# Two conditional layers and a routed expert layer on one core: reordering the switch from the first layer to the expert blocks, and the routing of the third pair of batches

## The chip, the cores and the metric

The kernel runs on one core of a Trainium2 chip. A core has five engines with queues of their own: TensorE (PE in the profile) for matmuls, VectorE (DVE), ScalarE (ACT), GpSimd (POOL) and SyncE (SP), which only issues DMAs here. The engines meet at semaphores. The metric is the device time of one execution in microseconds.

## What is computed

`x` holds 8 batches of 256 tokens of 256 values. The reference, cut down to its shape:

```python
# L0_cond: a shared gated FFN and one picked by the batch's label, mixed by a small gate
share = (gelu(x @ sWi0) * (x @ sWi1)) @ sWo
own   = (gelu(x @ Wi0[label]) * (x @ Wi1[label])) @ Wo[label]
w     = softmax(relu(concat(own[:, 0], share[:, 0]) @ g0) @ g1)
y     = own * w[0] + share * w[1]
# L0_ffn: layer norm, router, top 2 of 8 experts for each token
xn    = layernorm(y) * gamma + beta
probs = softmax(clip(xn @ router_w.T))
for e in range(8):
    gate, up = split((xn * dense_gate[:, e]) @ gate_up_w[e].T)
    out += (silu(gate) * up) @ down_w[e].T
x = x + (y + out)
# L1_cond (a small adapter and layer norm) and L1_ffn (a quantised FFN) follow
```

## The kernel before, in words

The program has three stages. **The conditional layer** (`cond_pe`, `cond_dve`, `cond_act`, `cond_pool`, `cond_sp`) runs over the 8 batches `i`, each in 8 pairs `p` of hidden chunks. Around the matmuls of batch `i` it does the gate, the norm and the routing of batch `i - 1`. **The expert blocks** (`moe_*`) come next: the tokens are sorted by expert into 39 blocks of 128 rows. A row's place is worked out for two batches at a time (a pair of batches `n`, four in all): `route_dve` with its steps "probs", "first", "second" and "place" picks the two experts of each token, TensorE adds up how many rows come before ("prefix") and in all ("count"), and POOL writes the places to DRAM with 8 indirect DMAs for each pair (`scatter_places`, line 499). `table_dve` ("read", "counts", "blocks") then says which expert and which rows each block has. This is done in three phases: blocks 0 to 8 after four batches, blocks 9 to 16 after six, blocks 17 to 38 after all eight. SP loads the table's entries (line 321) after the blocks of the phase are known and all places are written, and POOL gathers the rows of a block by its entry (`gather_shown`, line 1093).

**One block** on TensorE is `gate_up` (12 matmuls, lines 1375 to 1377), any extra steps (`STEPS_IN`), `transpose_x` of the next block's rows (line 1362), `down` of the block before (12 matmuls, lines 1398 to 1400), and `transpose_h` (line 1385). ACT does silu (line 1169), the high half of the next block's rows (`split_x`, line 1157), the result of the block before (`emit`, line 1164), and the high half of the hidden values (line 1180). DVE does the product (line 1253), the low half of the rows (line 1238), whatever `between(j)` holds, and the low half of the hidden values (line 1262), for which `down` waits. The first 18 blocks (`SHOWN`) are written out, so that `between`, `STEPS_IN` and the ifs of POOL and ACT can place the leftovers of the conditional layer in them: the gate, norm and routing of the last batch, and the routing of the third and fourth pairs. From block 18 on the blocks are loops without such extras.

Every engine runs its queue in order, so the order written in `between`, `STEPS_IN`, `block` and the loop of POOL is the schedule. At the switch between the stages, ACT's queue reads: the last `hid_hl`, `normalise` of batch 6 (line 571), a small silu that brings its table load (line 633), the first rows' split (line 1157), `move_out` of the last batch's expert half (line 565), then silu of block 0. TensorE has transposed the first rows just before the last `down` of the conditional layer (`first_rows`).

The places and counts of all pairs lie in one PSUM bank, `pR`, which also holds the gate's values of the last batch (`columns`, `hidden`):

```python
pP, pC = pR[:, 256:256 + GE], pR[:, 256 + GE:256 + GE + E]
...
if step == "prefix":
    pe.wait_ge(mask_done, g + 1)
    pe.wait_ge(dlt_done, min(2 * g + 4, NB))
```

so that the third pair's prefix waits until the last batch's gate has been read (`dlt_done`).

## Time and profile before

| | us |
|---|---|
| median of 3 executions | 596.22 (596.17, 596.22, 599.38) |
| profiled execution | 598.88 |
| its span | 597.1 |
| TensorE busy | 549.8 (92%) |
| DVE busy | 425.2 (71%) |
| ACT busy | 304.4 (51%) |
| POOL busy | 225.9 (38%) |
| mean granted clock of TensorE | 0.964 |

The span runs from the first to the last instruction of the profiled execution. 1.78 us of its time lie around the span, and the execution took 2.66 us more than the median. The granted clock is 1.00 where TensorE runs at 2.4 GHz and 0.50 where it runs at 1.2 GHz. The conditional layer ends at about 289 us of the span, the blocks at about 496 us.

### The profile page before, as it was taken

What the parts mean: (1) busy time and instruction counts of PE and PEld (TensorE: products, weight loads), DVE (VectorE), ACT (ScalarE), POOL (GpSimd) and SP (SyncE); (2) the same over time, 40 slices, a digit from 0 to 9 for tenths busy, and PEclk for the clock granted to TensorE, in tenths of its full rate; (3) what the DMA queues carried; (4) which work ended last, traced back from release to release, by engine and by line L of the source; (5) the groups of instructions that cost most, each with busy time, mean ns of one, the idle gap of its engine ahead of it and who ended that gap; (6) DMA issues with size and microseconds to landing.
All of it is one profiled execution on the core that took longest, in us unless ns stands there. A gap on an engine that the chain in (4) does not pass through costs nothing.

```text
span 597.1 us, 12477 instructions
## 1 busy us (share of the span) xinstructions
PE 549.8 (92%) x4082; PEld 408.5 (68%) x4083; DVE 425.2 (71%) x831; ACT 304.4 (51%) x470; POOL 225.9 (38%) x279
## 2 busy tenths in 40 slices
PE   7899999999998999989699779998999998988991
PEld 4788888888897888868366546665666664643371
DVE  2979988887989889998378545544446662988693
ACT  4857664656555564645444323443333333678380
POOL 2000131505035550555536484744445541830022
PEclk9999999999999999989799988999999999999687
DMA  7995246273544526443310171226332214400003
GB/s 251 315 327 204 76 149 218 78 227 139 168 164 159 184 80 220 142 143 90 89 36 20 46 247 38 56 65 203 80 89 62 63 45 159 141 0 1 1 22 120
DMA packets 58659, 73.36 MB, mean 123 GB/s; under 512 B 15796, under 2 KB 48948, under 8 KB 58612
## 3 DMA queue, kind: packets, MB, share of 16 engines
q1 hardware_dynamic: 53844, 62.42, 32.6%
q0 software_dynamic: 4768, 10.30, 5.6%
q8 instruction: 31, 0.51, 0.3%
q14 instruction: 16, 0.13, 0.1%
HBM read 60.94 MB, written 11.76 MB: 122 GB/s over the span
## 4 chain that ended last, share of the span: by engine, by line
PE 54%; DVE 16%; issue 11%; POOL 9%; ACT 6%; DMA 2%; SPq 0%; POOLq 0%; ACTq 0%; DVEq 0%
PE psum_half L1375 5%; PE psum_half L1376 5%; PE psum_half L1377 5%; PE psum_half L916 4%; PE psum_half L918 4%; PE psum_half L917 4%; DVE ffn_area L820 3%; PE psum_half L1398 3%; PE psum_half L1400 3%; PE psum_half L1399 3%; PE psum_half L1385 2%; DVE moe_area L820 2%; DVE hid_hl L810 2%; DVE hid L802 2%; PE psum_half L939 2%
## 5 line engine op out<-in xcount | busy, mean ns | idle before, releaser
L916 PE MATMUL psum_half<-xt_area,ffn_area 128*128 128x256 f16 x512 | 139.5, 273 | 1.9 <-DVE ffn_area L787 1.4
L918 PE MATMUL psum_half<-xt_area,ffn_area 128*128 128x256 f16 x512 | 139.6, 273 | 0.0
L917 PE MATMUL psum_half<-xt_area,ffn_area 128*128 128x256 f16 x512 | 139.5, 273 | 0.0
L939 PE MATMUL psum_half<-ffn_area,hid_hl 128*128 128x256 f16 x256 | 70.3, 275 | 5.7 <-ACT E_out L565 5.6
L602 ACT ACTIVATE gelu_g<-psum_half 128x512 f32<-128x512 f32 x64 | 37.9, 592 | 73.4 <-PE psum_half L918 73.3
L942 PE MATMUL psum_half<-ffn_area,hid_hl 128*128 128x256 f16 x256 | 70.4, 275 | 0.0
L941 PE MATMUL psum_half<-ffn_area,hid_hl 128*128 128x256 f16 x256 | 70.4, 275 | 0.0
L1375 PE MATMUL psum_half<-moe_area,ffn_area 128*128 x156 | 60.7, 389 | 6.0 <-DVE ffn_area L1238 4.9
L820 DVE SCALAR_TENSOR_TENSOR ffn_area<-stage,ffn_area 128x1024 f16<-128x1024 f32 x46 | 60.8, 1338 | 3.0 <-ACT ffn_area L615 2.3
L1376 PE MATMUL psum_half<-moe_area,ffn_area 128*128 x156 | 60.7, 389 | 0.0
L1377 PE MATMUL psum_half<-moe_area,ffn_area 128*128 x156 | 60.5, 388 | 0.0
L1253 DVE SCALAR_TENSOR_TENSOR hid<-psum_half,book,gelu_g 128x512 f32<-128x512 f32 x39 | 29.3, 750 | 42.5 <-PE psum_half L1377 42.5
L802 DVE SCALAR_TENSOR_TENSOR hid<-psum_half,gelu_g 128x512 f32<-128x512 f32 x64 | 44.1, 689 | 20.5 <-ACT gelu_g L602 18.4
L916 PEld LDWEIGHTS psum_half<-xt_area,ffn_area 128*128 128x128 f16 x512 | 50.6, 99 | 8.3 <-DVE ffn_area L787 1.7
L917 PEld LDWEIGHTS psum_half<-xt_area,ffn_area 128*128 128x128 f16 x512 | 50.1, 98 | 6.5
L619 ACT ACTIVATE hid_hl<-hid 128x512 f16<-128x512 f32 x64 | 39.9, 624 | 27.9 <-DVE hid L802 27.0
L918 PEld LDWEIGHTS psum_half<-xt_area,ffn_area 128*128 128x128 f16 x512 | 50.1, 98 | 5.8
L459 POOL TENSOR_TENSOR tiny<-tiny 128x2 f32<-128x2 f32 x8 | 5.7, 714 | 124.3 <-DVE tiny L652 124.3
L810 DVE TENSOR_TENSOR hid_hl<-hid,hid_hl 128x512 f16<-128x512 f32 x64 | 43.8, 685 | 7.4 <-ACT hid_hl L619 7.4
L1398 PE MATMUL psum_half<-moe_area,hid_hl 128*128 x156 | 43.7, 280 | 4.8 <-DVE hid_hl L1262 4.7
L615 ACT ACTIVATE ffn_area<-stage 128x1024 f16<-128x1024 f32 x46 | 47.3, 1048 | 0.0
L1400 PE MATMUL psum_half<-moe_area,hid_hl 128*128 x156 | 43.7, 280 | 0.0
(257 smaller groups left out, 1157.7 us busy)
## 6 DMA issues: line engine op xcount, KB each, us to landing
stage<-in_Wi SPq DMA_DIRECT2D x16, 1024.0 KB, 4.9
stage<-in_guT SPq DMA_DIRECT2D x8, 1024.0 KB, 5.8
stage<-in_Wo SPq DMA_DIRECT2D x7, 1024.0 KB, 6.4
ffn_area<-moe_rows SPq DMA_DIRECT2D x16, 256.0 KB, 4.5
xt_area<-in_dnT SPq DMA_DIRECT2D x6, 512.0 KB, 7.2
xb_sb<-in_x SPq DMA_DIRECT2D x8, 256.0 KB, 2.8
residual_rows<-xb_sb SPq DMA_DIRECT2D x8, 256.0 KB, 7.2
xn_rows<-XN SPq DMA_DIRECT2D x8, 256.0 KB, 7.5
```

The source lines that it names most:

```text
L820: nc.vector.scalar_tensor_tensor(flat3(lo), src, scale, flat3(hi), ALU.mult, ALU.subtract).then_inc(conv_lo, 1)
L916: nc.tensor.matmul(o, wh[:, k, f], XTh[:, k, tok], start=(k == 0), stop=False)
L917: nc.tensor.matmul(o, wh[:, k, f], XTl[:, k, tok], start=False, stop=False)
L918: last = nc.tensor.matmul(o, wl[:, k, f], XTh[:, k, tok], start=False, stop=(k == KD - 1))
L939: nc.tensor.matmul(pD[:, t, 0:D], hh, woh[:, f, :], start=(p % PAIRS == 0 and c == 0), stop=False)
L941: nc.tensor.matmul(pD[:, t, 0:D], hh, wol[:, f, :], start=False, stop=False)
L942: last = nc.tensor.matmul(pD[:, t, 0:D], hl, woh[:, f, :], start=False, stop=(p % PAIRS == PAIRS - 1 and c == 1))
L1375: nc.tensor.matmul(bank[:, :], xgT[:, 0, k, :], wh, start=(k == 0), stop=False)
L1376: nc.tensor.matmul(bank[:, :], xgT[:, 1, k, :], wh, start=False, stop=False)
L1377: last = nc.tensor.matmul(bank[:, :], xgT[:, 0, k, :], wl, start=False, stop=(k == KD - 1))
L1398: nc.tensor.matmul(o, hT[:, 0, k, :], wh, start=(k == 0), stop=False)
L1400: last = nc.tensor.matmul(o, hT[:, 0, k, :], wl, start=False, stop=(k == KE - 1))
```

## The change

- ACT does the first rows' split and `move_out` right after the conditional layer's last `hid_hl`; the silu table load and `normalise` of batch 6 come behind them.
- DVE does "probs" and "first" of the third pair (`n` = 2) ahead of block 0, "second" in block 0, "place" in block 1 (before: ahead of and in blocks 0, 2, 3). The gate of the last batch stays in blocks 1 to 4, behind these steps. `table_dve` of phase 1 moves from blocks 4, 5, 7 to blocks 1, 2, 3.
- The places and counts of the third and fourth pairs get columns of another bank, `halves[1][:, 1, :]`, so their "prefix" and "count" wait for the gate's reads no more. "place" waits for `count_done` too.
- TensorE's extra steps move accordingly: "prefix" 2 and "count" 1 from block 3 to 1, "transpose" and "logits" of batch 6 from blocks 0 and 1 to 2 and 3, those of batch 7 from 7 and 8 to 6 and 7, "prefix" 3 and "count" 2 from 11 to 10.
- POOL writes the third pair's places in blocks 1 to 3 (before: block 3, around the norm's root), the root moves to block 4, the second `route_power` from block 8 to 7, and the fourth pair's places are written in blocks 10 and 11 (before: 11).

```diff
-        pP, pC = pR[:, 256:256 + GE], pR[:, 256 + GE:256 + GE + E]
+        pP, pC = [[bank[:, 256 + lo:256 + hi] for bank in (pR, halves[1][:, 1, :])] for lo, hi in ((0, GE), (GE, GE + E))]
...
-                    if p == 7 and not first:
+                    if p == 7 and not first and not (isinstance(i, int) and i == NB - 1):
                         normalise(act, i - 1)
...
             iteration(NB - 1)
-            nc.scalar.activation(tiny[:, 52:53], ones[:, 0:1], ACT.Silu)
...
             if step == "place":
                 dve.wait_ge(prefix_done, n + 1)
+                if n > 1:
+                    dve.wait_ge(count_done, n)
...
             if step == "prefix":
                 pe.wait_ge(mask_done, g + 1)
-                pe.wait_ge(dlt_done, min(2 * g + 4, NB))
+                if g < 2:
+                    pe.wait_ge(dlt_done, 2 * g + 4)
...
             if step == "count":
                 pe.wait_ge(mask_done, g + 2)
-                pe.wait_ge(dlt_done, min(2 * g + 6, NB))
+                if g == 0:
+                    pe.wait_ge(dlt_done, 6)
...
             for j in range(SHOWN):
                 if j + UNR + 1 < SHOWN + UNR:
                     gather_shown(j + UNR + 1)
+                if j == 1:
+                    place_rows(pool, 2)
+                    scatter_places(range(0, 3))
                 if j == 2:
                     gate_power(pool, g)
+                    scatter_places(range(3, 6))
                 if j == 3:
-                    place_rows(pool, 2)
-                    scatter_places(range(0, 5))
+                    scatter_places(range(6, GA))
+                if j == 4:
                     pool.wait_ge(bn_done, NB)
                     lk(nc.gpsimd.tensor_tensor(vpe, mv[:, :, 1], eps2, ALU.add))
                     nc.gpsimd.tensor_tensor(rstd, vpe, mhalf, ALU.pow).then_inc(rstd_done, 1)
-                    scatter_places(range(5, GA))
                 if j == 6:
                     route_power(pool, g - 1)
-                if j == 8:
+                if j == 7:
                     route_power(pool, g)
+                if j == 10:
+                    place_rows(pool, 3)
+                    scatter_places(range(0, 4))
                 if j == 11:
-                    place_rows(pool, 3)
-                    scatter_places(range(0, GA))
+                    scatter_places(range(4, GA))
...
-                if isinstance(j, int) and j == 0:
+                if isinstance(j, int) and j == 2:
                     turned_out(act, NB - 2)
-                if isinstance(j, int) and j == 7:
+                if isinstance(j, int) and j == 6:
                     turned_out(act, NB - 1)
...
             split_x(0)
             act.wait_ge(y_done, NB - 1)
             move_out(act, E_out, NB * NP)
+            nc.scalar.activation(tiny[:, 52:53], ones[:, 0:1], ACT.Silu)
+            normalise(act, NB - 2)
...
             g = NB - 1
+            route_dve(dve, "probs", 2, rl)
+            route_dve(dve, "first", 2, rl)
...
             def between(j):
                 if j == 0:
-                    route_dve(dve, "probs", 2, rl)
-                    route_dve(dve, "first", 2, rl)
+                    route_dve(dve, "second", 2, rl)
                 if j == 1:
+                    route_dve(dve, "place", 2, rl)
+                    table_dve(dve, "read", 1, tl)
                     gate_dve(dve, held, 1, g, gl)
                 if j == 2:
+                    table_dve(dve, "counts", 1, tl)
                     gate_dve(dve, held, 2, g, gl)
-                    route_dve(dve, "second", 2, rl)
                 if j == 3:
-                    route_dve(dve, "place", 2, rl)
+                    table_dve(dve, "blocks", 1, tl)
                     gate_dve(dve, held, 3, g, gl)
                     gate_dve(dve, held, 4, g, gl)
                 if j == 4:
                     gate_dve(dve, held, 5, g, gl)
                     logits_dve(dve, g - 1, rl)
-                    table_dve(dve, "read", 1, tl)
                 if j == 5:
                     add_last_residual()
-                    table_dve(dve, "counts", 1, tl)
-                if j == 6:
                     finish_rows()
                 if j == 7:
-                    table_dve(dve, "blocks", 1, tl)
+                    logits_dve(dve, g, rl)
                 if j == 8:
-                    logits_dve(dve, g, rl)
-                if j == 9:
                     route_dve(dve, "probs", 3, rl)
                     route_dve(dve, "first", 3, rl)
...
-        STEPS_IN = {0: [("columns", NB - 1), ("transpose", NB - 2)], 1: [("logits", NB - 2)], 2: [("hidden", NB - 1)],
-                    3: [("count", 1), ("prefix", 2)], 7: [("transpose", NB - 1)], 8: [("logits", NB - 1)],
-                    11: [("count", 2), ("prefix", 3)]}
+        STEPS_IN = {0: [("columns", NB - 1)], 1: [("prefix", 2), ("count", 1)], 2: [("hidden", NB - 1), ("transpose", NB - 2)],
+                    3: [("logits", NB - 2)], 6: [("transpose", NB - 1)], 7: [("logits", NB - 1)],
+                    10: [("prefix", 3), ("count", 2)]}
```

## Rows read from the trace of the kernel before

**Rows 1.** Stretches: length, busy (count) PE, PEld, DVE, ACT, POOL; clock, DMA, GB/s.

```profile
289.20:367.14 77.94, 65.78 (x391) 41.26 (x392) 42.88 (x135) 27.35 (x54) 42.22 (x42) 0.89 0.27 85
293.50:298.60 5.10, 5.10 (x12) 1.57 (x12) 0.00 (x0) 0.69 (x1) 1.32 (x2) 0.50 0.41 129
342.70:346.40 3.70, 3.69 (x19) 2.85 (x20) 0.42 (x1) 0.77 (x2) 3.65 (x2) 0.55 0.28 73
357.80:363.60 5.80, 5.75 (x22) 3.50 (x23) 3.02 (x11) 0.98 (x2) 2.40 (x3) 0.50 0.26 85
371.00:408.00 37.00, 37.00 (x247) 24.82 (x246) 18.82 (x45) 15.53 (x30) 22.53 (x26) 1.00 0.21 57
417.20:421.80 4.60, 4.60 (x30) 3.02 (x31) 1.54 (x3) 1.67 (x3) 1.19 (x2) 1.00 0.42 111
```

**Rows 2.** Waits, 289 to 371 us: us in total, times, longest.

```profile
PE psum_half L1375 <- DVE ffn_area L1238: 4.9, 2, 4.3
DVE book L699 <- POOL book L469: 4.1, 1, 4.1
```

**Rows 3.** Timeline of ACT at the switch: start, us, engine, line, operation.

```profile
290.00 1.09 ACT L571 ACTIVATE XN<-XN,tiny 128x256 f32<-128x256 f32 x2 [3.28 <-POOL tiny L477]
291.11 1.28 ACT L633 ACT_TABLE_LOAD   x1
...
292.51 0.36 ACT L1157 ACTIVATE ffn_area<-psum_half 128x256 f16<-128x256 f32 x1
292.78 0.59 ACT L565 ACTIVATE E_out<-psum_half 128x512 f32<-128x512 f32 x1
296.25 0.69 ACT L1169 ACTIVATE gelu_g<-psum_half,book 128x512 f32<-128x512 f32 x1 [2.89 <-PE psum_half L1377]
```

**Rows 4.** Timeline of DVE at the switch.

```profile
287.37 1.22 DVE L820 SCALAR_TENSOR_TENSOR moe_area<-xt_area,moe_area 128x1024 f16<-128x1024 f32 x1
```

**Rows 5.** Timeline of TensorE: starts of blocks 0 and 1, rows of blocks 9, 23.

```profile
293.48 0.60 PE L1375 MATMUL psum_half<-moe_area,ffn_area 128*128 x1 [4.30 <-DVE ffn_area L1238]
...
300.93 0.39 PE L1375 MATMUL psum_half<-moe_area,ffn_area 128*128 x1 [0.58 <-DVE ffn_area L1238]
...
342.71 0.44 PE L1362 MATMUL psum_half<-ident,ffn_area 128*128 128x128 f32 x2 [2.12 <-DMA ffn_area<-xn_rows,book]
...
417.18 0.44 PE L1362 MATMUL psum_half<-ident,ffn_area 128*128 128x128 f32 x2 [1.74 <-DMA ffn_area<-xn_rows,book]
```

**Rows 6.** Stretch of one block without extras, columns as in the first group.

```profile
383.67:388.23 4.56, 4.56 (x32) 3.04 (x31) 1.78 (x4) 2.05 (x4) 3.34 (x5) 1.00 0.35 92
```

**Rows 7.** Stretches of DVE's steps: length, DVE busy (count), clock, DMA, GB/s.

```profile
300.71:303.18 2.47, 2.09 (x13) 1.00 0.19 53
311.79:313.50 1.71, 1.47 (x10) 1.00 0.19 62
315.46:316.69 1.23, 1.06 (x7) 1.00 0.09 20
305.55:307.57 2.02, 1.88 (x7) 1.00 0.24 73
310.54:311.79 1.25, 1.15 (x8) 1.00 0.08 20
316.69:318.53 1.84, 1.70 (x7) 1.00 0.20 62
325.66:328.14 2.48, 2.10 (x12) 1.00 0.03 2
334.95:336.89 1.94, 1.51 (x9) 1.00 0.00 0
329.74:332.04 2.30, 2.20 (x5) 1.00 0.24 77
```

**Rows 8.** Timeline of POOL: one of the third pair's places.

```profile
319.00 0.98 POOL L499 DMA_INDIRECT placed_rows<-book  x1 [0.30 <-issue]
```

**Rows 9.** Timeline of SP: the table entries of blocks 9 to 16.

```profile
337.46 8.65 SPq L321 DMA_DIRECT2D book<-placed_rows  x8
```

More of the change, by code:

```diff
@@ L713, in route_dve @@
                 dve.wait_ge(prefix_done, n + 1)
+                if n > 1:
+                    dve.wait_ge(count_done, n)
                 if n:
                     dve.wait_ge(routed, 16 * GA * n)
-                lk(v.tensor_tensor(pos_te, pP.rearrange("p (t e) -> p t e", e=E),
+                lk(v.tensor_tensor(pos_te, pP[n // 2].rearrange("p (t e) -> p t e", e=E),
                                    ecap[:, 0:E].unsqueeze(1).to_broadcast([P, GT, E]), ALU.add))
@@ L745, in table_dve @@
                 dve.wait_ge(count_done, phase + 1)
-                v.tensor_scalar(nb_e.bitcast(I32), pC[0:1, :], float(P - 1 if phase == 2 else 0), None,
+                v.tensor_scalar(nb_e.bitcast(I32), pC[min(phase, 1)][0:1, :], float(P - 1 if phase == 2 else 0), None,
                                 ALU.add).then_inc(count_read, 1)
@@ L879, in gate_pe @@
                 pe.wait_ge(mask_done, g + 1)
-                pe.wait_ge(dlt_done, min(2 * g + 4, NB))
+                if g < 2:
+                    pe.wait_ge(dlt_done, 2 * g + 4)
                 if g == 1:
                     pe.wait_ge(count_read, 1)
-                m = masks[g % 2]
-                nc.tensor.matmul(pP, upper_h[:, :], m[:, E:], start=True, stop=False, skip_group_check=True)
+                m, places = masks[g % 2], pP[g // 2]
+                nc.tensor.matmul(places, upper_h[:, :], m[:, E:], start=True, stop=False, skip_group_check=True)
                 for n in range(GT):
-                    last = nc.tensor.matmul(pP[:, n * E:], ones_h[:, :], m[:, 0:(GT - n) * E], start=False,
+                    last = nc.tensor.matmul(places[:, n * E:], ones_h[:, :], m[:, 0:(GT - n) * E], start=False,
                                             stop=(n == GT - 1), skip_group_check=True)
@@ L894, in gate_pe @@
                     pe.wait_ge(count_read, g)
-                nc.tensor.matmul(pC, ones_h[:, :], masks[g % 2][:, 0:E], start=True, stop=True,
+                nc.tensor.matmul(pC[min(g, 1)], ones_h[:, :], masks[g % 2][:, 0:E], start=True, stop=True,
                                  skip_group_check=True).then_inc(count_done, 1)
@@ L1270, in finish_rows @@
                 dve.wait_ge(rstd_done, NB)
+                dve.wait_ge(res_done, NB)
                 for t in range(TB):
@@ L1299, in between @@
                     logits_dve(dve, g - 1, rl)
-                    table_dve(dve, "read", 1, tl)
                 if j == 5:
                     add_last_residual()
-                    table_dve(dve, "counts", 1, tl)
-                if j == 6:
                     finish_rows()
                 if j == 7:
-                    table_dve(dve, "blocks", 1, tl)
+                    logits_dve(dve, g, rl)
                 if j == 8:
-                    logits_dve(dve, g, rl)
-                if j == 9:
                     route_dve(dve, "probs", 3, rl)
                     route_dve(dve, "first", 3, rl)
+                if j == 9:
+                    route_dve(dve, "second", 3, rl)
                 if j == 10:
-                    route_dve(dve, "second", 3, rl)
+                    route_dve(dve, "place", 3, rl)
+                    table_dve(dve, "read", 2, tl)
                 if j == 11:
-                    route_dve(dve, "place", 3, rl)
+                    table_dve(dve, "counts", 2, tl)
                 if j == 12:
-                    table_dve(dve, "read", 2, tl)
-                    table_dve(dve, "counts", 2, tl)
-                if j == 13:
                     table_dve(dve, "blocks", 2, tl)
```

## Prediction

> **What bounds the kernel now.** I read the page first: TensorE is busy 92% of the span, so only what makes TensorE idle or slow is worth anything, and only where it is idle or slow. The change touches the stretch from the end of the conditional layer (289.2 us) to the start of block 12 (367.1 us). In the view of stretches [rows 1] TensorE is busy 65.8 us of these 77.9, so it is idle 12.2 us. Three stretches inside it run at the 1.2 GHz level or nearly so: 5.10 us busy at 0.50, 3.69 at 0.55, 5.75 at 0.50. At the other level they would have taken 2.55, 1.66 and 2.88 us less, 7.1 us together. So 19.3 us of this window are lost, and the rest, 58.6 us, is work that both kernels do, since TensorE's extra steps are the same ones in another order. A block without extras has a pitch of 4.56 us and TensorE is busy through all of it [rows 6]. From block 12 to 22 nothing is lost, clock 1.00 [rows 1].
>
> The view of waits [rows 2] then says who makes TensorE idle. TensorE waits 4.9 us for DVE's split of the rows, 4.3 of them at once: that is the switch. DVE waits 4.1 us for POOL's power ahead of "probs" of the fourth pair, and TensorE stops behind that. And the timeline has TensorE waiting 2.12 us for the gathered rows of block 9 [rows 5]. Each of the three long stops is followed by one of the three slow stretches [rows 1, 5], so a stop costs more than it lasts.
>
> The timeline at the switch [rows 3] shows why: ACT waits for the root, runs `normalise` (1.09 us, to 291.09), loads the table (1.28), does the split at 292.51 only, and `move_out` after it. The rows to be split had been transposed at 287.9, before the last 12 matmuls of the conditional layer, and these end at about 289.2.
>
> **Part 1: ACT's queue at the switch.** In the changed kernel ACT splits at 287.9 to 288.3, which is free. DVE is in its last weight conversion until 288.6 [rows 4], then does its half (0.42): 289.0. TensorE starts block 0 at 289.2, not at 293.48 [rows 5], with no stop ahead of it and so at the higher level. That takes away 4.3 us of stop and 2.55 us of slow matmuls [rows 1].
>
> What is late next is silu of block 0. `move_out` (0.59) waits for the last matmul: 289.2 to 289.8. Then the table load (1.28) to 291.1 and `normalise` (1.09) to 292.3; the root it needs was there before 290.0 [rows 3]. Silu (0.69) runs to 293.0, DVE's product, one of the four instructions that make up its 1.78 us in a block [rows 6], to 293.7, and TensorE's `transpose_h` and block 1 follow: block 1 starts at 294.3, not at 300.93 [rows 5]. TensorE has by then finished `gate_up` 0, "columns" and `transpose_x` at about 292.4 and stands still for 1.45 us. So `normalise` and the load, which cost nothing where they stand behind a busy TensorE, cost 1.5 us here. Behind them wait POOL's affine of batch 6 and gather 3; the rows of block 3 are wanted ten us later, and the transpose of batch 6 has moved to block 2 for that.
>
> The Trainium skill speaks against this part: the page "ScalarE: Activation LUTs", section "What ACT_TABLE_LOAD costs", gives each switch of the table a drain of 1.38 us besides the load of 1.28. In this trace the load begins 0.02 us after `normalise` ends and the next instruction 0.01 us after the load [rows 3]. By the page silu of block 0 would come 1.4 us later than by the row, and block 1 with it. What such a delay would do is a rival below.
>
> **Part 2: DVE.** "Probs" and "first" (2.47 us [rows 7]) run from 289.0 to 291.5, while DVE would wait for silu 0 anyway: nothing. In a block DVE has 1.78 us of its own in a pitch of 4.56 [rows 6], so 2.6 to 2.8 us are free for `between`. Against that, from [rows 7]: block 0 gets "second", 1.71; block 1 "place", "read" and the first gate step, 1.23 + 0.2 + 2.02 = 3.4; block 2 "counts" and the second gate step, 2.48 + 1.25 = 3.7; block 3 "blocks" and gate steps three and four, 1.94 + 1.84 = 3.8; block 4 some 1.8; block 5 the residual (0.7) and the last rows' norm (2.30), 3.0. Blocks 1 to 3 are over, by 0.7 + 1.0 + 1.1 = 2.8 us, but TensorE has extras there too: prefix and count 0.35 in block 1, hidden and transpose 0.9 in block 2, logits 0.8 in block 3, each of which gives DVE as much time. I followed the queues block by block: TensorE waits 0.2 us for the gate's product in block 2, nothing for block 2's hidden values, 0.8 for those of block 3, and DVE has caught up in block 4. In sum 1.0 us. Before, these blocks were nearly free of stops, so this is a new cost.
>
> **Part 3: POOL and the table of blocks 9 to 16.** "Place" of the third pair ends at about 299.7, not at 316.7. POOL then has in its queue 8 writes, 0.98 + 0.30 us each [rows 8], and the gathers and scatters at the same pitch: with the wait for the gate's difference (about 307.7) the eighth write goes out at 316.4, and has landed at about 319. Their experts and rows are known at 311.3, so SP starts its 8 entries at 319.4 instead of 337.46 [rows 9]. From that start to the use of the rows of block 9 there lie 5.25 us here (337.46 to 342.71 [rows 5, 9]): ready at 325, wanted at 334. The stop of 2.12 us and its slow stretch (1.66) go, and the stop of 1.1 us at block 8 for the table. SP's large weight loads follow at 329 to 332, where POOL has its gathers two blocks ahead.
>
> The root for the last batch comes behind the third scatter of results, at about 321.0. DVE is at `finish_rows` at 320.1 and waits 0.9 us; the norm's 2.30 us then end at 323.4, while TensorE reaches the transpose of batch 7 at 322.75: 0.75 us of stop.
>
> **Part 4: the fourth pair's routing.** The second `route_power` is one position earlier, and POOL reaches it with no backlog: it ends at 334.4, and DVE wants it at 335.1. The wait of 4.1 us [rows 2], TensorE's stop behind it, and the slow stretch (2.88) go. The fourth pair's 8 writes fill five blocks of POOL's spare time; gathers run up to four blocks ahead, so nothing waits.
>
> **The new bank** adds no instruction. Its one new wait (`count_done` ahead of "place") is for a matmul 0.1 us behind the prefix: bounded by 0 and 0.2 us.
>
> **The sum.** Lost before: 19.3. Lost after: 1.5 (silu 0) + 1.0 (DVE in blocks 2 to 4) + 0.75 (transpose of batch 7) = 3.3. That gives 16.0. By block starts, my following of the queues puts block 12 at 349.8, against 367.1: 17.3. The two ways differ because a stop's first 0.1 to 0.2 us count as busy. I take 16.8. Behind block 12 the blocks run at their pitch in both. One stop stands there: the rows of block 23 wait 1.74 us while SP's 8 residual loads fill the DMA engines [rows 5]. SP's start shifts against the blocks by 1 to 2 us, so this can become 0 to 3: no change, with 1.5 either way.
>
> Against the profiled execution that is 598.88 - 16.8 = 582.1, against the median 596.22 - 16.8 = 579.4. Where the 2.66 us between the two lie, one trace can't tell; if one of the slow stretches is missing in the faster executions, part of the gain is missing too. The stops behind them stand in queue order in every execution, so I take the median: **579.4**.
>
> **Rivals.**
> 1. *The clock falls in the new stop of block 0.* The stop is 1.45 us by my sum. The stop of 1.74 us at block 23 was followed by 4.6 us at 1.00, the one of 2.12 us by the 0.55 stretch [rows 1, 5]. If the level falls, blocks 1 and 2 lose 2.55 us as block 0 did: 582. Chance 0.15.
> 2. *The drain after `move_out`.* In the trace the load stands behind `normalise`; in the changed kernel it stands behind an instruction that reads PSUM. If ACT must run empty first, for no longer than another load takes (1.28), the stop grows to 2.7 us and the level falls as well: 579.4 + 1.28 + 2.55 = 583.2. [Rows 3], with 0.02 us ahead of the load, speak against it. Chance 0.05. The drain of that page would make it 583.3.
> 3. *DVE becomes the bound.* Its steps are chains with a wait between each two instructions, and if the gaps grow beside more traffic, or the third scatter holds the root back, blocks 1 to 5 lose 2.8 us for the steps as they stand and 1 to 2 for the root instead of 1.75: 581 to 584. Chance 0.12.
> 4. *The gain at block 9 stays away.* If the eighth write lands 8 us later than I have it, SP is late again and the stop moves rather than goes: 2.1 + 1.7 + 1.1 are missing, 584. Chance 0.04.
> 5. *Slower.* With no stops left TensorE works without a break from 289 us on. Should the level then fall by itself and stay, every us at 0.50 costs half a us; from 35 us on the gain is gone. At 70 us it is 596.22 + 18 = 614. Against it: 37 us fully busy at 1.00 [rows 1]. Chance 0.02.
>
> That leaves 0.62 for the forecast, 577 to 581.5 with the bounds above. The range is 576.5 to 584.5; it leaves out rival 5, and the slow tail of 3. A kernel's time can be told from no change at 1%, 590.3 to 602.2 here. Faster by over 1%: 0.96; within 1%: 0.02; slower: 0.02.
>
> **What the profile after should show.** Block 0's first matmul at 289.2 with no wait ahead of it; ACT's order split, `move_out`, load, silu's dummy, `normalise`, silu; a stop of 1.4 us ahead of block 0's `transpose_h`; clock 1.00 from 289 to the end of the blocks; SP's line for 8 entries near 319; no wait of DVE for the power above 1 us; block 12 near 350. I am wrong if a slow stretch stays in the window, or if DVE's `between` in blocks 1 to 3 stops TensorE for more than 2 us in all.

## The result and the profile after

| | median us | runs us | ratio to before, 95% interval |
|---|---|---|---|
| before, on the same chip | 597.52 | 596.17 to 599.38 | |
| changed kernel | 580.51 | 580.18 to 583.30 | 0.9727, 0.9693 to 0.9761 |
| changed kernel, a second time (before: 597.53) | 580.28 | 578.77 to 583.01 | 0.9705, 0.9677 to 0.9732 |

The change gains 17.0 us by the medians, 2.7% by the ratio. The profiled execution took 583.30 us, with a span of 581.5 (before: 598.88 and 597.1).

The page of the changed kernel, its first part (busy time and share of the span):

```profile
span 581.5 us, 12473 instructions
PE 543.2 (93%) x4082; PEld 407.7 (70%) x4083; DVE 423.2 (73%) x831; ACT 304.7 (52%) x470; POOL 225.4 (39%) x279
```

That share says little: the 17 us lie in one window of 80. The view of stretches, first of the kernel before, then of the changed one, each from the end of the conditional layer's matmuls to the transpose of block 13's rows (length, busy of PE, PEld, DVE, ACT, POOL; clock, DMA, GB/s):

```profile
289.20:369.70 80.50, 68.34 (x402) 42.47 (x403) 44.03 (x138) 28.78 (x56) 43.41 (x44) 0.89 0.27 84
```

```profile
289.50:353.10 63.60, 60.74 (x404) 39.65 (x403) 45.11 (x145) 28.51 (x55) 44.84 (x46) 1.00 0.34 103
```

The same matmuls (402 and 404 in the records) take 63.6 us instead of 80.5. Both ways of losing time went: idle TensorE from 12.16 us to 2.86, and busy time from 68.34 to 60.74 because the granted clock is 1.00 from end to end instead of 0.89 on average.

The timeline of ACT at the switch, changed kernel, answers to [rows 3]:

```profile
288.40 0.38 ACT L1165 ACTIVATE ffn_area<-psum_half 128x256 f16<-128x256 f32 x1 [1.25 <-PE psum_half L1371]
289.77 0.60 ACT L565 ACTIVATE E_out<-psum_half 128x512 f32<-128x512 f32 x1 [0.99 <-PE psum_half L945]
290.38 1.28 ACT L1194 ACT_TABLE_LOAD   x1
291.68 0.20 ACT L1194 ACTIVATE tiny<-ones 128x1 f32<-128x1 f32 x1
291.79 1.08 ACT L571 ACTIVATE XN<-XN,tiny 128x256 f32<-128x256 f32 x2
292.77 0.67 ACT L1177 ACTIVATE gelu_g<-psum_half,book 128x512 f32<-128x512 f32 x1
```

The split (L1165) now stands first, and silu of block 0 (L1177) carries the table load and `normalise` ahead of it. The load begins 0.01 us after `move_out` ends: no drain.

The timeline of TensorE, changed kernel: every stop over 0.2 us between block 0 and block 24, with the first matmuls of blocks 0 and 1 (answers to [rows 5]):

```profile
289.51 0.38 PE L1384 MATMUL psum_half<-moe_area,ffn_area 128*128 x1
...
294.34 0.66 PE L1394 MATMUL psum_half<-ident,hid 128*128 128x128 f32 x4 [1.37 <-DVE hid L1263]
294.83 0.38 PE L1384 MATMUL psum_half<-moe_area,ffn_area 128*128 x1
...
314.16 0.28 PE L1407 MATMUL psum_half<-moe_area,hid_hl 128*128 x1 [0.58 <-DVE hid_hl L1272]
...
324.13 0.66 PE L869 MATMUL psum_half<-ident,XN 128*128 128x128 f32 x4 [0.91 <-DVE XN L1290]
...
400.48 0.44 PE L1371 MATMUL psum_half<-ident,ffn_area 128*128 128x128 f32 x2 [1.61 <-DMA ffn_area<-xn_rows,book]
```

1.37 + 0.58 + 0.91 = 2.86: these three are all that the window still loses. The fourth row is block 23's, outside the window and as before. Of the kernel before, [rows 5] show the stops of 4.30, 0.58 and 2.12 us. The timeline of TensorE, kernel before, has three more of over 0.5 us in the window:

```profile
337.04 0.39 PE L1375 MATMUL psum_half<-moe_area,ffn_area 128*128 x1 [1.14 <-DVE book L781]
...
354.51 0.44 PE L1362 MATMUL psum_half<-ident,ffn_area 128*128 128x128 f32 x2 [0.76 <-DMA ffn_area<-xn_rows,book]
357.85 0.39 PE L1398 MATMUL psum_half<-moe_area,hid_hl 128*128 x1 [2.90 <-DVE hid_hl L1262]
```

All of these are gone. The 2.90 us are the stop behind POOL's second power, and the stretch at 0.50 of [rows 1] stands right behind it.

POOL and SP of the changed kernel, timeline (answers to [rows 8, 9]): the last write of the third pair, the root, the second power, and the table entries:

```profile
317.14 0.97 POOL L499 DMA_INDIRECT placed_rows<-book  x1 [0.30 <-issue]
...
320.98 0.72 POOL L1139 TENSOR_TENSOR tiny<-tiny 128x2 f32<-128x2 f32 x1
...
332.43 2.93 POOL L469 TENSOR_TENSOR book<-tiny,amax 128x16 f32<-128x16 f32 x1
```

```profile
320.05 8.51 SPq L321 DMA_DIRECT2D book<-placed_rows  x8
```

SP's entries start 17.4 us earlier than in [rows 9]. Power ends at 335.36, and DVE takes it up at 335.97 without a wait.

### The profile page after: what moved, and what is told of

Its sections match the earlier page's. It is cut to its first block, busy times and chain, and to the rows that moved or that the text cites. A ratio compares the mean times of both kernels' runs of the same rounds, so it can differ in the third digit from the quotient of the medians.

```text
span 581.5 us, 12473 instructions
## 1 busy us (share of the span) xinstructions
PE 543.2 (93%) x4082; PEld 407.7 (70%) x4083; DVE 423.2 (73%) x831; ACT 304.7 (52%) x470; POOL 225.4 (39%) x279
## 4 chain that ended last, share of the span: by engine, by line
PE 50%; DVE 16%; issue 10%; POOL 8%; DMA 7%; ACT 6%; SPq 1%; POOLq 0%; ACTq 0%; DVEq 0%
PE psum_half L1384 5%; PE psum_half L1385 5%; PE psum_half L1386 5%; DVE ffn_area L821 3%; PE psum_half L919 3%; PE psum_half L921 3%; PE psum_half L920 3%; POOL placed_rows L499 3%; PE psum_half L1407 3%; PE psum_half L1409 2%; PE psum_half L1408 2%; PE psum_half L1394 2%; DVE moe_area L821 2%; DVE hid L803 2%; DVE hid_hl L811 2%
## 5 line engine op out<-in xcount | busy, mean ns | idle before, releaser
L803 DVE SCALAR_TENSOR_TENSOR hid<-psum_half,gelu_g 128x512 f32<-128x512 f32 x64 | 44.1, 689 | 21.2 <-ACT gelu_g L602 19.3
L1384 PE MATMUL psum_half<-moe_area,ffn_area 128*128 x156 | 59.2, 380 | 0.0
L1385 PE MATMUL psum_half<-moe_area,ffn_area 128*128 x156 | 59.2, 380 | 0.0
L1386 PE MATMUL psum_half<-moe_area,ffn_area 128*128 x156 | 59.2, 380 | 0.0
L1407 PE MATMUL psum_half<-moe_area,hid_hl 128*128 x156 | 42.6, 273 | 2.1 <-DVE hid_hl L1272 2.1
L1272 DVE TENSOR_TENSOR hid_hl<-psum_half,hid_hl 128x512 f16<-128x512 f32 x39 | 26.9, 690 | 23.2 <-ACT hid_hl L1188 23.1
```

Source lines behind the costliest of these rows:

```text
L803: nc.vector.scalar_tensor_tensor(hid[:, :, :], pL[q][:, :].rearrange("p (c s) -> p c s", c=2), SH / (SX * SW), gelu_g[:, :, :], ALU.mult, ...
L1384: nc.tensor.matmul(bank[:, :], xgT[:, 0, k, :], wh, start=(k == 0), stop=False)
L1385: nc.tensor.matmul(bank[:, :], xgT[:, 1, k, :], wh, start=False, stop=False)
L1386: last = nc.tensor.matmul(bank[:, :], xgT[:, 0, k, :], wl, start=False, stop=(k == KD - 1))
L1407: nc.tensor.matmul(o, hT[:, 0, k, :], wh, start=(k == 0), stop=False)
```

## The experiments

**How they are compared.** The times of one kernel scatter by 2 to 8.5 us between executions (the kernel before, executed beside e6, e10, e11 and e12: 591.9 to 600.4), more than many edits are worth. So each profiled execution is also read by the starts of the transposes of the gathered rows (`transpose_x`, the matmul of ident and ffn_area). x0 is the one for block 0, ahead of the last 12 matmuls of the conditional layer; the others are given as us behind x0 (which itself lies at 286.0 to 288.3). The window of the change ends at x13; x38 is the last one looked at; the tail is from there to the end of the span.

| kernel | median (range) | ratio, 95% | x1 | x2 | x13 | x22 | x24 | x38 | tail |
|---|---|---|---|---|---|---|---|---|---|
| before | 597.5 (596.2–599.4) | | 12.07 | 16.88 | 82.27 | 123.26 | 134.42 | 198.71 | 110.9 |
| changed | 580.5 (580.2–583.3) | 0.9727 | 4.58 | 9.67 | 65.21 | 106.21 | 117.24 | 181.53 | 112.0 |
| changed, again | 580.3 (578.8–583.0) | 0.9705 | 4.67 | 9.68 | 65.21 | 106.20 | 117.29 | 181.59 | 107.3 |
| e1 | 594.8 (590.8–596.1) | 0.9968 (0.9929–1.0007) | 8.55 | 13.91 | 78.85 | 119.84 | 130.09 | 194.38 | 111.3 |
| e2 | 583.6 (583.1–586.0) | 0.9811 (0.9735–0.9886) | 11.61 | 15.82 | 71.29 | 112.29 | 123.11 | 187.40 | 106.3 |
| e3 | 586.0 (583.5–586.5) | 0.9827 (0.9752–0.9903) | 4.63 | 9.68 | 73.59 | 114.58 | 126.29 | 190.58 | 106.2 |
| e4 | 596.8 (594.3–598.7) | 1.0024 (0.9986–1.0062) | 11.90 | 16.71 | 81.99 | 122.99 | 133.94 | 198.23 | 111.3 |
| e5 | 581.5 (577.4–583.6) | 0.9698 (0.9662–0.9734) | 4.57 | 9.84 | 65.49 | 106.48 | 117.18 | 181.47 | 111.9 |
| e6 | 582.9 (581.8–583.4) | 0.9765 (0.9709–0.9822) | 4.65 | 15.11 | 70.67 | 111.66 | 122.42 | 186.72 | 106.6 |
| e7 | 579.1 (577.2–581.7) | 0.9684 (0.9654–0.9715) | 4.59 | 9.67 | 64.44 | 105.43 | 118.77 | 183.06 | 106.7 |
| e9 | 575.0 (574.2–576.3) | 0.9611 (0.9586–0.9637) | 4.66 | 9.67 | 65.21 | 106.20 | 115.31 | 179.61 | 107.5 |
| e10 | 576.1 (574.3–577.9) | 0.9652 (0.9607–0.9697) | 4.64 | 8.84 | 63.64 | 104.63 | 113.75 | 178.04 | 108.3 |
| e11 | 583.0 (581.2–583.5) | 0.9759 (0.9701–0.9817) | 4.59 | 9.71 | 70.09 | 111.08 | 121.73 | 186.02 | 107.3 |
| e12 | 576.9 (574.6–581.4) | 0.9679 (0.9628–0.9730) | 4.57 | 8.78 | 64.31 | 105.30 | 116.39 | 180.69 | 106.2 |

Ratios are to the kernel before on the same chip, whose median there was 597.06 (e1 to e4), 597.53 (e5, e7, e9) or 597.47 (the others). Two executions of the changed kernel agree to 0.1 us in every x and differ by 4.7 us in the tail. So an x shows half a microsecond where the median doesn't. Each x is one execution's.

**e1: part 1 alone**, on the kernel before: ACT's order at the switch, and nothing else.

```
+                    if p == 7 and not first and not (isinstance(i, int) and i == NB - 1):
...
             move_out(act, E_out, NB * NP)
+            nc.scalar.activation(tiny[:, 52:53], ones[:, 0:1], ACT.Silu)
+            normalise(act, NB - 2)
```

> The kernel before with ACT's new order at the switch and nothing else (split and move_out first, then table load and normalise). My theory: block 0 starts about 4.3 us earlier, but block 0 still has the transpose of batch 6 on TensorE, which needs normalise (now ending at about 292.9) and POOL's affine (until about 295.6). So TensorE stops for about 3 us inside block 0, the clock falls there, and block 1 starts at about 297.7 instead of 300.9. Gain 1 to 3 us of the 17: the new order pays only with the steps moved behind it. Rival, that the two parts simply add up: block 1 starts at 294.4 and the gain is 6 to 7 us.

The window gained 3.4 us (82.27 to 78.85), a little over the 1 to 3 that I expected; the median gained 1.9 by the ratio, with no change just inside its interval. Timeline of TensorE, e1:

```profile
294.58 1.11 PE L867 MATMUL psum_half<-ident,XN 128*128 128x128 f32 x4 [2.99 <-POOL XN L484]
...
297.14 0.61 PE L1376 MATMUL psum_half<-moe_area,ffn_area 128*128 x1 [0.17 <-DVE ffn_area L1239]
```

The stretch behind the stop, e1:

```profile
294.58:297.70 3.12, 2.95 (x12) 2.28 (x13) 1.02 (x5) 1.45 (x3) 2.01 (x2) 0.50 0.41 126
```

Block 0 starts at once, but in the old order of steps TensorE comes to the transpose of batch 6 in block 0, and that waits for `normalise` and POOL's two products behind it. The stop moved and shrank from 4.30 to 2.99, and the granted clock was 0.50 behind it for 3.1 us (294.58 to 297.70), which costs 1.6. So part 1 needs part 2's "transpose in block 2" to be worth its full price. The stop at block 9 (2.08 us) remained.

**e2: all but part 1**, the changed kernel with ACT's order of before.

```
-                    if p == 7 and not first and not (isinstance(i, int) and i == NB - 1):
+                    if p == 7 and not first:
...
-            normalise(act, NB - 2)
```

> The changed kernel with ACT's old order at the switch (normalise and table load ahead of the first split). My theory: the stop of 4.3 us and the slow block 0 come back, block 1 starts at about 300.5 instead of 294.8, all behind it keeps its gain: 5.5 to 6.5 us slower than the changed kernel, 10 to 12 us faster than before. Rival (the gain came mostly from the switch): nearly all of the gain is lost, within 4 us of before.

Timeline of TensorE, e2:

```profile
293.67 0.61 PE L1383 MATMUL psum_half<-moe_area,ffn_area 128*128 x1 [4.29 <-DVE ffn_area L1247]
```

The stop of before is back, and the window is 6.1 us longer than the changed kernel's. The other stops of before stay away: against before it gains 11.0. Alone the two halves bring 3.4 and 11.0, together 17.1. The 2.7 us between arise at the switch: by x2, e1 gains 3.0 and e2 1.1, both together 7.2, and the 3.2 us between these are e1's stop and its slow stretch (2.99 + 1.6) less the stop of 1.37 that the changed kernel has there. Only both halves together take them away. Behind x2, e1 gets 0.4 us more.

**e3: POOL's share of parts 3 and 4 taken back**, the changed kernel with POOL's positions of before. DVE's earlier "place" and table stay.

```
-                if j == 1:
-                    place_rows(pool, 2)
-                    scatter_places(range(0, 3))
...
+                    place_rows(pool, 2)
+                    scatter_places(range(0, 5))
                     pool.wait_ge(bn_done, NB)
...
-                if j == 7:
+                if j == 8:
                     route_power(pool, g)
```

> The changed kernel with POOL's old positions: all 8 places of the third pair in block 3 around the root, the second route_power in block 8, the fourth pair's places in block 11. My theory: the eighth place lands some 5 us later, which block 9 does not feel (its rows are ready at about 331, wanted at 335), but the second power ends at 338 to 341 while DVE wants it at 336, so DVE waits 2 to 5 us ahead of probs of the fourth pair and TensorE stops behind it: 1 to 5 us slower than the changed kernel. The root comes 1 to 2 us earlier, which takes the stop of 0.9 us in block 6 away. Rival (POOL's positions do not matter once place is early): the same as the changed kernel within 1 us.

The window grew by 8.4 us, more than any of my figures. Timeline of TensorE and one stretch, e3:

```profile
335.05 0.28 PE L1402 MATMUL psum_half<-moe_area,hid_hl 128*128 x1 [1.46 <-DVE hid_hl L1267]
...
345.08 0.39 PE L1402 MATMUL psum_half<-moe_area,hid_hl 128*128 x1 [5.31 <-DVE hid_hl L1267]
```

```profile
345.00:350.00 5.00, 4.92 (x20) 3.27 (x21) 3.02 (x11) 0.98 (x2) 1.00 (x1) 0.50 0.07 22
```

With the writes where they were, POOL runs both powers late: DVE waits 3.8 us for the first and 5.8 for the second, TensorE 1.46 and 5.31, and after the second the clock is 0.50 for 5 us. 1.46 + 5.31 + 2.5 is 9.3; about 1 comes off, as the root comes earlier here and block 6 has no stop (x9 is at 45.55, not 46.75). The stop at block 9 did not come back: POOL's new positions are not what takes it away, their value is the room that they give the powers. That leaves DVE's earlier "place" and table for the stops at blocks 8 and 9; no run takes these back alone, so it is argued from the times of SP's entries and not shown.

**e11: the power alone one position later** (`j == 7` to `j == 8` for `route_power`), the changed kernel otherwise.

> The changed kernel with the second route_power in POOL's block 8 again, nothing else undone. My theory: it ends 2.6 us later, at about 338; DVE, which reaches probs of the fourth pair at 336, waits 2 us, and TensorE stops less than 1 us in block 9 without a fall of the clock: 0.5 to 1.5 us slower than the changed kernel. So of the 8 us that all of POOL's old positions cost, most come from the places in one burst. Rival (the power's position is the cause of that loss): 5 us or more slower.

Timeline of TensorE and the stretch behind the stop, e11:

```profile
342.40 0.28 PE L1407 MATMUL psum_half<-moe_area,hid_hl 128*128 x1 [3.08 <-DVE hid_hl L1272]
```

```profile
342.40:347.40 5.00, 5.00 (x24) 3.21 (x25) 2.97 (x11) 1.06 (x3) 1.00 (x1) 0.66 0.10 37
```

I missed this: it cost 4.9 us (x13 70.09). The power begins at 336.04 instead of 332.43, since POOL's gather ahead of it waits 1.63 us for a buffer of rows that a transpose has to free; it ends at 338.98, DVE waits 3.3 us for it, TensorE 3.08, and 5 us behind the stop have a clock of 0.66, which costs 5 x 0.34 = 1.7: 4.8 together. One line of the diff makes more than half of e3's 8.4. In the changed kernel the power ends only 0.6 us before DVE wants it. What makes up the other 3.5 us of e3 no run takes apart.

**e4: the bank alone**, on the kernel before.

```
-        pP, pC = pR[:, 256:256 + GE], pR[:, 256 + GE:256 + GE + E]
+        pP, pC = [[bank[:, 256 + lo:256 + hi] for bank in (pR, halves[1][:, 1, :])] for lo, hi in ((0, GE), (GE, GE + E))]
...
+                if n > 1:
+                    dve.wait_ge(count_done, n)
```

> The kernel before with the third and fourth pairs' places and counts in their own bank and the waits on the gate dropped, nothing moved. My theory: nothing, since prefix and count stand behind the gate's steps in TensorE's queue anyway: within 0.5 us of before. Rival (two accumulations in one bank with down's, or DVE's reads there, cost something): 1 us or more slower.

Nothing: 1.0024 (0.9986 to 1.0062), x13 at 81.99 against 82.27. The bank only lets the third pair's routing run before the gates; by itself it has no time.

**e6: two more table loads** ahead of `normalise`, the changed kernel otherwise. The two added activations write to columns that nobody reads.

```
             nc.scalar.activation(tiny[:, 52:53], ones[:, 0:1], ACT.Silu)
+            nc.scalar.activation(tiny[:, 62:63], ones[:, 0:1], ACT.Gelu_apprx_tanh)
+            nc.scalar.activation(tiny[:, 63:64], ones[:, 0:1], ACT.Silu)
             normalise(act, NB - 2)
```

> The changed kernel with two more table loads (gelu's and silu's again) between the silu load and normalise. My theory: silu 0 comes 2 x 1.28 us and two small activations later, the stop in block 0 grows from 1.3 to about 4.2 us, and TensorE's clock falls in it: the rows of block 13 come 5 to 6 us later than in the changed kernel, twice what was put on ACT. If a switch also drained ACT for 1.4 us when loads stand behind each other, the stop would be 7 us. Rival (something else is as late as silu): 2.8 us or less are lost.

Timeline of ACT, then of TensorE with a stretch, e6:

```profile
288.52 0.60 ACT L565 ACTIVATE E_out<-psum_half 128x512 f32<-128x512 f32 x1 [0.99 <-PE psum_half L945]
289.14 1.28 ACT L1194 ACT_TABLE_LOAD   x1
290.43 0.20 ACT L1194 ACTIVATE tiny<-ones 128x1 f32<-128x1 f32 x1
290.64 1.28 ACT L1195 ACT_TABLE_LOAD   x1
291.93 0.20 ACT L1195 ACTIVATE tiny<-ones 128x1 f32<-128x1 f32 x1
292.14 1.28 ACT L1196 ACT_TABLE_LOAD   x1
```

```profile
296.10 1.12 PE L1396 MATMUL psum_half<-ident,hid 128*128 128x128 f32 x4 [4.31 <-DVE hid L1265]
```

```profile
296.00:301.00 5.00, 4.90 (x14) 2.37 (x15) 3.07 (x11) 1.28 (x2) 3.27 (x3) 0.50 0.39 98
```

Three loads stand 1.50 us apart, each 1.28 with 0.01 to 0.02 around it: none has a drain. The 1.38 us of drain that the Trainium skill gives ("ScalarE: Activation LUTs", section "What ACT_TABLE_LOAD costs") are in none of the four switches seen here, so the measurement decides, and rival 2 is out. 3.0 us more on ACT made the stop 2.9 longer (1.37 to 4.31), and the clock then was 0.50 for 5 us: x2 is 5.4 later. Rival 1 was no fancy: the stop of 1.37 keeps the clock, one of 4.31 in the same place loses it.

**e5: `normalise` behind silu of block 0**, to take the stop of 1.37 away.

```
             nc.scalar.activation(tiny[:, 52:53], ones[:, 0:1], ACT.Silu)
-            normalise(act, NB - 2)
...
+                if isinstance(j, int) and j == 0:
+                    normalise(act, NB - 2)
```

> The changed kernel with normalise of batch 6 moved behind silu and the split of block 0 on ACT. My theory: silu 0 starts at about 291.9 instead of 292.8, the stop of 1.37 us ahead of transpose_h 0 shrinks to about 0.4, POOL's affine comes about 1 us later, which block 2's transpose does not feel: 0.9 to 1.1 us faster than the changed kernel. Rival (POOL's queue is what sets the time behind it: gather 3 and the third pair's places shift too): nothing gained, the stop in block 6 grows by as much.

The stop shrank to 0.40, and nothing was gained: x2 9.84, x13 65.49 (changed: 9.67, 65.21). I had expected 0.9 to 1.1; the rival had the gain eaten in block 6, and the stop there stayed at 0.91. The timelines of DVE and then of POOL, e5, show what took it:

```profile
294.76 0.19 DVE L693 TENSOR_REDUCE book<-book 128x4 f32<-128x32 f32 x1
294.98 1.10 DVE L694 TENSOR_TENSOR stats<-rev_e,book 128x32 f32<-128x32 f32 x1
...
296.34 0.23 DVE L709 TENSOR_REDUCE book<-book 128x8 f32<-128x40 bf16 x1
296.60 0.86 DVE L710 CAST book<-book 128x8 bf16<-128x8 f32 x1
```

```profile
294.77 1.26 POOL L483 TENSOR_TENSOR XN<-XN,gam 128x512 f32<-128x512 f32 x1 [4.13 <-ACT XN L571]
296.12 1.32 POOL L484 TENSOR_TENSOR XN<-XN,bet 128x512 f32<-128x512 f32 x1
```

Steps that take 0.17 to 0.25 us elsewhere take 1.10 and 0.86 here. L694 ends at 296.08 and POOL's L483 at 296.03; L710 ends at 297.46 and L484 at 297.44. TensorE's prefix waits behind them. My theory for the next runs: DVE's instructions stand still until POOL's end. In the changed kernel the same happens once (L691, 294.74, 0.85 long; POOL's L484 ends at 295.54). The Trainium skill has this rule: by the page "SBUF — State Buffer", section "SBUF: two separate sides", DVE and GpSimd share one port pair as an exclusive lock for a whole instruction, and of DVE only instructions in a 2-port mode or with two SBUF inputs need it. The rows agree for L691 and L694, which have two inputs in SBUF, and for the reduction L709, which has one and keeps its 0.23 though it begins 0.22 us behind L484. The cast L710 has one input too; that it ran in a 2-port mode no run shows.

**e12: e5, and POOL's two products held until DVE has done "second"**. Gather 3, which stood behind the products, goes ahead of them.

```
                 norm_root(pool, g, lk)
+                if i == NB - 1:
+                    gather(UNR)
+                    pool.wait_ge(mask_done, 3)
                 norm_affine(pool, g, lk)
```

> The changed kernel with normalise behind silu 0 as tried before, and POOL's affine of batch 6 held back behind gather 3 and until DVE's second of the third pair is done (mask_done 3). My theory: what ate the gain of the earlier silu were DVE's small instructions on two SBUF inputs, or in a faster mode, which stood still until POOL's multiplication and addition of the affine had ended (1.10 and 0.86 us instead of 0.19 and 0.17). Out of their way, all DVE instructions of second take 0.17 to 0.23, prefix is not waited for, and the rows of block 2 are transposed 0.8 to 1.0 us earlier than in the changed kernel. Rival (the long instructions have another cause, such as ACT's work on XN): they stay long, and nothing is gained.

Timelines of DVE and then of POOL, e12:

```profile
292.69 0.19 DVE L697 TENSOR_TENSOR stats<-rev_e,book 128x32 f32<-128x32 f32 x1
...
293.40 0.17 DVE L713 CAST book<-book 128x8 bf16<-128x8 f32 x1
```

```profile
293.66 1.26 POOL L483 TENSOR_TENSOR XN<-XN,gam 128x512 f32<-128x512 f32 x1 [3.64 <-DVE book L713]
```

The same two steps are at 0.19 and 0.17 again, x2 is 0.9 earlier and x13 0.9: e5's idea was right and the collision had eaten it. The work is the same in both and only the order of POOL's queue differs, so the theory holds.

**e7: the root ahead of the gather** of block 4's position, the changed kernel otherwise.

```
+                if j == 4:
+                    pool.wait_ge(bn_done, NB)
+                    lk(nc.gpsimd.tensor_tensor(vpe, mv[:, :, 1], eps2, ALU.add))
+                    nc.gpsimd.tensor_tensor(rstd, vpe, mhalf, ALU.pow).then_inc(rstd_done, 1)
                 if j + UNR + 1 < SHOWN + UNR:
                     gather_shown(j + UNR + 1)
```

> The changed kernel with the last batch's root ahead of the gather in POOL's block 4, not behind it. My theory: rstd comes 1.3 us earlier, DVE's wait of 1.3 us at finish_rows and TensorE's stop of 0.9 us in block 6 go: 0.9 us faster than the changed kernel. Rival (DVE's steps of block 5 are the bound): the stop shrinks by less than 0.3 us.

The stop in block 6 went and x13 came 0.77 us earlier. By x24 the kernel was 1.5 us later than the changed one. Timeline of TensorE, e7:

```profile
400.00 0.44 PE L1371 MATMUL psum_half<-ident,ffn_area 128*128 128x128 f32 x2 [2.24 <-DMA ffn_area<-xn_rows,book]
```

The stretch from there on, e7, then the changed kernel:

```profile
400.00:405.00 5.00, 5.00 (x24) 3.26 (x25) 1.54 (x3) 0.98 (x2) 1.19 (x2) 0.66 0.19 44
```

```profile
400.00:405.00 5.00, 4.52 (x30) 2.93 (x31) 1.54 (x3) 1.67 (x3) 1.60 (x4) 1.00 0.34 86
```

The rows of block 23 came later against SP's burst of residual loads, and the stop became 2.24 us instead of 1.61. Behind it the clock was 0.66 for 5 us, 1.7 us lost; 0.63 + 1.7 is the 2.3 by which the gain of 0.8 turned into a loss of 1.5, some 75 us later. That the shift of 0.8 us made the stop longer isn't shown: e12 is 0.9 us earlier than the changed kernel as well, and its stop there is 1.72 us with the clock at 1.00. Nor is the loss of clock the rule for this length. Timeline of TensorE and the stretch behind the stop at block 23, e3:

```profile
409.25 0.44 PE L1366 MATMUL psum_half<-ident,ffn_area 128*128 128x128 f32 x2 [2.29 <-DMA ffn_area<-xn_rows,book]
```

```profile
409.25:414.25 5.00, 5.00 (x33) 3.32 (x34) 1.54 (x3) 1.67 (x3) 1.20 (x2) 1.00 0.28 71
```

The median of e7 (579.1) is no worse than the changed kernel's.

**e9: the residual loads spaced**, two to a block over blocks 22 to 25, the changed kernel otherwise.

```
+                sp.wait_ge(gu_done, 2 * (22 + b // 2) + 1)
                 sp.dma_start(X[:, t, :], res_dram…
```

> The changed kernel with SP's 8 residual loads spread two to a block over blocks 22 to 25 by waits on gu_done. My theory: the rows of block 23 wait because the 8 loads fill the DMA engines, so the stop of 1.6 us goes: 1.6 us faster than the changed kernel. Rival (the gather is late by itself, issued 4 us ahead of its use): the stop stays at 1 us or more, or comes up in several blocks.

The view of SP's issues, the changed kernel and then e9:

```profile
391.09 4.36 SPq L1226 DMA_DIRECT2D stage<-residual_rows  x8
```

```profile
397.07 14.50 SPq L1227 DMA_DIRECT2D stage<-residual_rows  x8
```

The stop at block 23 is gone, x24 and x38 come 1.9 us earlier. The median fell by 5.3, to 575.0 (0.9611, 0.9586 to 0.9637), in five executions within 2.2 us of each other. 1.9 of that is shown; the other 3 would have to lie in the tail, which the five times put on the short side each time (107.5 in the profile). Whether the spacing does that too, I haven't shown: other kernels had short tails in some of their executions without it.

**e10: e12, e7 and e9 together.**

> The edits that paid, together: normalise and affine as in the kernel before this one, the last root ahead of the gather, residual loads spread over blocks 22 to 25. My theory: 0.9 + 0.8 + 1.9 = 3.6 us faster than the changed kernel up to the last block's rows. Rival (they share one cover, so that one stop takes over from the other): less than 2.5 us.

x38 is 3.5 us earlier than the changed kernel's (0.9 + 0.8 + 1.9 = 3.6 expected from the parts), the earliest of all. Its median, 576.1, can't be told from e9's 575.0: its tail was 108.3 in the profile. Both beat the kernel before. Against the changed one e9's ratio stands clear (0.9586–0.9637 against 0.9677–0.9732); e10's interval (0.9607–0.9697) overlaps with it, and its gain is shown by the x's.

## Why the prediction held, point by point

**The sum.** The window was to lose 3.3 us instead of 19.3, and block 12 to start 60.6 us behind block 0; measured 2.86 and 61.06 (289.51 to 350.57). The gain to x13 is 17.06 against my 16.8. The 16.8 was a choice between two ways that gave 16.0 and 17.3, so that it is so close is in part luck. The first was low because it counted 7.1 us for the slow clock, and TensorE's busy time fell by 7.6 (68.34 to 60.74); the idle time fell by 9.3 (12.16 to 2.86), where it had 12.2 less 3.3, 8.9. The median of 580.51 is 1.1 above 579.4, and all of it is the base: the kernel before had 596.22 in the three runs shown and 597.52 in the five of the comparison, and 597.52 - 16.8 is 580.7.

**Part 1**, right: block 0 without a stop, its stop ahead of `transpose_h` 1.37 (forecast 1.45), the clock at 1.00 as in the forecast and not as in rival 1. Its worth, 6.85 less 1.45 in the sum (5.4), is 6.1 by e2, but 3.4 by e1, without the transpose of batch 6 moved to block 2. The prediction named that move; it didn't say that part 1 without it is worth half.

**Part 2**, right in kind, high in size: 0.2 + 0.8 were forecast in blocks 2 and 4; there was nothing in block 2 and 0.58 in block 4. What I hadn't seen is that a part of DVE's time in block 0's "second" was no work but a wait beside POOL's addition (L691 took 0.85 us instead of 0.19). The description of the change has two things otherwise than the kernels: before, no step of the third pair stood ahead of block 0 ("probs" and "first" stood in it); and `finish_rows`, now in block 5, has a new wait for `res_done`, which it leaves out.

**Part 3**, right: SP's entries at 320.05 (forecast 319.4), the last write at 317.14 (316.4), the root at 320.98 (321.0); DVE waited 1.28 (0.9), and the stop in block 6 was 0.91 (0.75). The stop at block 9 and its slow stretch went, and the 1.14 us at block 8.

**Part 4**, right, but its margin was thin. The 2.90 us of stop behind the power went, with its slow stretch, the largest loss of the window after the switch; this stop stands in no row of the prediction, though its total has it. The steps behind the power moved as well, which the description of the change leaves out: "second" and "place" of the fourth pair from blocks 10 and 11 to 9 and 10, the table of the last phase from 12 and 13 to 10, 11 and 12. The margin: power ended at 335.36 (334.4) and was wanted at 335.97 (335.1). Either end moved by 0.9 us alike. A text that puts 0.7 us between two chains of 46 us should have made a lost race a rival; e11 shows a race lost by one position, at 4.9 us. The prediction had none for it: rival 3 stops at the root, rival 4 at SP.

**The bank**, right: nothing (e4).

**Block 23**: "no change, with 1.5 either way". 1.61 against 1.74. e7 shows that the 1.5 was no padding: in its execution 2.3 us were lost here.

**The rivals.** 1: not here, but e6 shows the mechanism with 2.9 us more of stop. 2: refuted (e6). 3: DVE did not become the bound; its two stops (0.58 and 0.91) are 1.5 us together. 4: SP was early. 5: TensorE worked 60.7 us of 63.6 at 1.00, so the level did not fall by itself here.

**What stays open** is the tail. Its level and its stops differ between executions of one kernel. Stretches from 493.8 to 503, of the two profiled executions of the changed kernel:

```profile
493.80:503.00 9.20, 9.20 (x25) 5.01 (x25) 6.15 (x20) 2.64 (x5) 6.17 (x8) 0.52 0.41 127
```

```profile
493.80:503.00 9.20, 9.20 (x48) 6.03 (x48) 9.07 (x27) 6.89 (x14) 8.33 (x12) 1.00 0.38 124
```

In the first, TensorE had stood still for 1.63 us at 493.77, for DVE's tiles (L1538); in the second the same wait was 0.44. Taken from the medians, the tail is 109.6 us before (597.5 less 1.75 outside the span and 486.2 to x38) and 109.2 after, each give or take 1 for x0: so it adds little to the gain, and much to the scatter. Why one execution has the longer wait and the next not, no run tells.

## What to carry to other kernels

Price a stop of TensorE by what the clock does behind it: here the stops of 1.74 us and below in the blocks cost themselves, and those of 2.08 to 5.31 us half to the whole of their length more, all but one (2.29 us in e3, which cost itself). So an order change that removes a long stop at the price of a short one pays more than the difference. When work is moved within an in-order engine, take the parts apart on paper in pairs: the same edit was worth 3.4 us alone and 6.1 with its partner, and a slack of under 1 us between two long chains is lost by one position in a queue (4.9 us). After a gain upstream, look at the next burst of transfers downstream before believing it; with the burst spaced the stop there was gone in both kernels that had it so (e9, e10).

## What the hardware showed that I hadn't expected

- **DVE instructions are stretched beside POOL's elementwise work.** A 128x32 product took 1.10 us instead of 0.19, and a cast of 128x8 0.86 instead of 0.17, ending within 0.05 us of POOL's 128x512 products; a reduction beside them kept its 0.23. Held apart in time (e12), all had their normal length. In the profile the wait looks like busy time of DVE.
- **The same length of stop can be followed by either level.** Behind 1.37 and 1.61 us the clock stayed at 1.00; behind 2.99 (e1), 4.31 (e6), 5.31 (e3) it was 0.50; behind 2.24 (e7) and 3.08 (e11) it was 0.66 on average over 5 us. But behind 2.29 us (e3) it was 1.00 for 5 us, and a stop of 1.63 us in the tail was followed by 9 us at 0.52.
- **No drain at table loads**: three in a row, 1.50 us apart with an activation of 0.20 after each.
- **Gathers are sensitive to other transfers**: TensorE waited 0.83 (e1) to 2.29 us (e3) for the rows of block 23 beside 8 loads of 256 KB issued within 4.1 to 4.6 us, and not at all beside the same 8 over 14.5 us (e9, e10).
